# The third part of a three-way split moves from GpSimd to VectorE

### Which function is being tuned?

```python
y = jnp.einsum('bchw,kc->bkhw', x, w1) + b1[None, :, None, None]        # 256 -> 128 channels
y = jax.nn.relu(_bn_nchw(y, g1, be1))
y = lax.conv_general_dilated(y, w2, ..., feature_group_count=P)         # 3x3, 32 paths
y = y + b2[None, :, None, None]
y = jax.nn.relu(_bn_nchw(y, g2, be2))                                   # the squeeze stage ends here
y = y.reshape(B, P, H_DIM, Hh, Ww)
y = jnp.einsum('bphxy,pch->bpcxy', y, w3) + b3[None, :, :, None, None]  # the expand stage: 4 -> 256, each path
y = jax.nn.relu(_bn_paths(y, g3, be3))
s = jnp.sum(y, axis=1) + x
return _bn_nchw(s, g4, be4)
```

### What was edited?

GpSimd's loop over the loads goes away. VectorE makes the same subtraction instead, for load m - 1 ahead of the second chunk's centring of load m, and for the last load after all centrings. The semaphores that it waits on and counts up are the same.

```diff
             for part in y1:
                 nc.gpsimd.memset(part[:, :, :].rearrange("p a n -> p (a n)").bitcast(F32), 0.0).then_inc(s_zero, 1)
-            for n in range(NLOAD):
-                pool.wait_ge(s_p[1], n + 1)
-                nc.gpsimd.tensor_tensor(yp[:, n % 2, 2, :], rest[:, n % 2, :], yp[:, n % 2, 1, :], ALU.subtract).then_inc(s_p[2], 1)
...
+            def third_part(m):
+                dve.wait_ge(s_p[1], m + 1)
+                nc.vector.tensor_tensor(yp[:, m % 2, 2, :], rest[:, m % 2, :], yp[:, m % 2, 1, :],
+                                        ALU.subtract).then_inc(s_p[2], 1)
+
             for n in range(NFILL):
+                if n % 4 == 1 and n > 1:
+                    third_part(n // 4 - 1)
                 if n % 4 == 2:
                     subtract_first_part(n // 4)
                 if n >= 2:
                     dve.wait_ge(s_tp, n - 1)
                 nc.vector.tensor_scalar(cen[:, n % 2, :], y2[:, CHUNK * n:CHUNK * n + CHUNK], tiny[:, 11:12], None,
                                         ALU.subtract).then_inc(s_cen, 1)
+            third_part(NLOAD - 1)
```

### Where does the old version spend its time?

The page is one execution under the profiler, slowest core; times in us unless marked ns, Lnnn a source line. Parts: engine busy times, 40 slices in busy tenths (PEclk is TensorE's granted clock), DMA queues, the critical chain, the costliest instruction groups (busy, mean ns, idle before and its releaser), DMA issues. The chain is left out here.

```text
span 6128.0 us, 65574 instructions
## 1 busy us (share of the span) xinstructions
PE 5095.8 (83%) x18918; PEld 2697.3 (44%) x18918; DVE 4663.4 (76%) x9303; ACT 2865.1 (47%) x5259; POOL 3193.2 (52%) x2880
## 2 busy tenths in 40 slices
PE   5889888888888888888888878889897965787875
PEld 2343343433433433433433367767674751222222
DVE  3879789888788888788799957566674247898986
ACT  2545455555555555555555533333333243545544
POOL 3656566666566666566577601111101027888885
PEclk7999999999999999999999999999898998999997
DMA  8999999999999999999999931230304032111112
GB/s 277 393 393 401 386 381 404 381 379 410 370 393 409 385 378 409 373 388 398 380 396 405 380 104 55 83 106 33 132 3 163 1 83 58 52 37 50 39 48 110
DMA packets 508430, 1535.89 MB, mean 251 GB/s; under 512 B 53060, under 2 KB 121668, under 8 KB 504139
## 3 DMA queue, kind: packets, MB, share of 16 engines
q0 software_dynamic: 341760, 1243.27, 52.4%
q1 hardware_dynamic: 166314, 288.42, 14.3%
HBM read 1358.25 MB, written 166.16 MB: 249 GB/s over the span
## 5 line engine op out<-in xcount | busy, mean ns | idle before, releaser
L293 POOL DMA_INDIRECT patch<-table,idx x2304 | 2188.4, 950 | 1309.5 <-DVE blend L545 839.8
L437 PE MATMUL bank<-cols,wdc_sb 128*128 128x512 f32 x4608 | 2411.6, 606 | 51.7 <-ACT cols L319 44.9
L545 DVE SCALAR_TENSOR_TENSOR bank<-patch,wgt,bank 128x256 f32<-128x256 f32 x4608 | 1911.2, 482 | 523.2 <-ACT bank L310 487.2
L310 ACT ACTIVATE bank<-patch,wgt 128x256 f32<-128x256 f32 x2304 | 1017.3, 469 | 1540.1 <-DMA patch<-table,idx 1449.7
L424 PEld LDWEIGHTS bank<-ident,blend 128*128 128x128 f32 x4608 | 580.3, 143 | 1830.9 <-DVE blend L545 1194.7
L424 PE MATMUL bank<-ident,blend 128*128 128x128 f32 x4608 | 946.3, 288 | 430.7 <-DVE blend L545 425.8
L545 DVE SCALAR_TENSOR_TENSOR blend<-patch,wgt,bank 128x256 f32<-128x256 f32 x2304 | 996.0, 473 | 0.0
L1801 DVE SCALAR_TENSOR_TENSOR total<-vslot,total 128x1024 f32<-128x1024 f32 x672 | 772.7, 1213 | 115.1 <-PE vslot L1610 95.5
L1728 POOL TENSOR_TENSOR acc<-tmpg,acc 128x1024 f32<-128x1024 f32 x320 | 746.1, 2362 | 168.7 <-ACT tmpg L1687 168.5
L437 PEld LDWEIGHTS bank<-cols,wdc_sb 128*128 128x128 f32 x4608 | 710.1, 194 | 80.8 <-issue 79.5
L319 ACT ACTIVATE cols<-bank 128x512 f32<-128x512 f32 x1152 | 668.4, 580 | 88.9 <-PE bank L424 87.7
(11 more groups left out here) (220 smaller groups left out, 5524.1 us busy)
## 6 DMA issues: line engine op xcount, KB each, us to landing
table<-turned SPq DMA_DIRECT2D x256, 256.0 KB, 9.7
patch<-table,idx POOLq DMA_INDIRECT x2304, 14.0
raw<-kept SPq DMA_DIRECT2D x128, 256.0 KB, 6.1
x<-xr POOLq DMA_DIRECT2D x64, 512.0 KB, 4.1
yv<-parts SPq DMA_DIRECT2D x384, 64.0 KB
xin<-x SPq DMA_DIRECT2D x32, 512.0 KB, 13.4
xin<-raw SPq DMA_DIRECT2D x32, 512.0 KB, 17.9
xr<-raw SPq DMA_DIRECT2D x32, 512.0 KB, 5.4
```

The source lines that it names most:

```text
L293: nc.gpsimd.indirect_dma_start(out=patch[:, J % PRING, :], out_offset=None, in_=table[b], in_offset=bass.IndirectOffsetOnAxis(ap=idx[:, q ...
L310: nc.scalar.activation(acc[J % ARING], patch[:, J % PRING, 0:C], ACT.Copy, scale=wgt[:, q % 2, t, k, 0:1]).then_inc(s_mul, 1)
L437: mm = nc.tensor.matmul(obank[oh][:, :], wdc_sb[:, h, k, oh * P:(oh + 1) * P], cols[:, S % CRING, h, :], start=(k == 0 and h == 0), stop=( ...
L545: nc.vector.scalar_tensor_tensor(out=blend[:, (J + i) % BRING, :] if corner == 3 else so_far, in0=patch[:, (J + i) % PRING, corner * C:(co ...
```

### How long did it take before?

| | us |
|---|---|
| median of 3 runs | 6135.86 (6134.58 to 6137.6) |
| the profiled execution's own time | 6129.78 |
| its span | 6128.0 |
| VectorE busy in the span | 4663.4 (76%) |
| GpSimd busy in the span | 3193.2 (52%) |
| ScalarE busy in the span | 2865.1 (47%) |
| VectorE's `rest` of the first and of the last load start at | 4979.5 and 5039.6 |

### Faster or slower?

Change in run time: -0.18%.

Over 20 runs of each kernel the median went from 6133.5 to 6121.7 us; the ratio is 0.9982, with a 95% interval of 0.9975 to 0.9988, so the kernel is 0.18% faster, about 11 us.

What follows compares the result with a forecast made beforehand. VectorE, held up by GpSimd, was taken to set the loop's pace, then a loop of about 7.3 us a load. 9 us over seven loads plus about 0.5 behind: 6135.9 - 9.5 = 6126.4, say 6126.5 us, range 6119 to 6133.

Steps and rivals of the forecast that it cites:

- Main cause: In the squeeze stage's last loop, GpSimd's 4.08 us subtraction holds up one VectorE centring, 3.91 us against 0.49, without a semaphore.
- The sum of VectorE's work: Per load in that loop: centring 3.42 us shorter, added subtraction 2.28 us; VectorE alone gains 1.14 us, needing about 6.4 us.
- The new pace: Same loop: about 7.3 us a load in place of 8.59, 1.3 us less, over seven loads 9 us.
- The step that failed: Claimed the pace-setting loop: `rest` 2.28, second part 1.91, two kept chunks 1.22, next first part 1.90 us, back to `rest`.
- The tail: After the last load: third part's 2.28 us fits VectorE's 3.78 us idle; about 0.5 us more returns from the operation behind.
- The slower side: If GpSimd doesn't cause the long centring, VectorE carries 18.2 us more, kernel 6154 us; slower by over 0.2%: chance 0.05.

### Why was the prediction right, and where one step of it was not?

The prediction said 9.5 us faster (6126.5 us, range 6119 to 6133). The medians differ by 11.8 us, the ratio of 0.9982 stands for about 11 us, and the measured 6121.7 us lies in the range. Of the 4.8 us between forecast and measured time about half is the starting point (6135.9 us from three runs, where twenty give 6133.5), and about half is gain that the forecast did not count.

- **Main cause: GpSimd's subtraction held VectorE up, and without it VectorE has room for the third part.** The prediction read this from one centring of 3.91 us beside one of 0.49 us, inside GpSimd's 4.08 us. It holds: the 32 centrings went from 37.8 to 14.7 us in all. The run that shows that it was GpSimd's running, and not the lateness of the third part, let GpSimd do an equal subtraction into a scratch tile beside the changed kernel's own work: 6150.95 us in place of 6121.7, and 10.69 us a load in place of 7.20, with a centring of 4.29 us. With half that subtraction the held centring was 2.35 us and the pace 8.76 us.
- **The sum of VectorE's work.** It expected 3.42 us off one centring and 2.28 us on for the third part, 1.14 us a load. From the first to the last `rest` VectorE's busy time fell from 50.94 to 43.84 us (23.1 us less for centrings, 16.1 us more for seven third parts), about 1.0 us a load. The loop's gain is larger, 9.71 us, because VectorE's idle time there fell too, from 9.17 to 6.56 us. The third part now costs nothing: with it made by nobody the pace stays at 7.20 us.
- **The new pace.** It forecast about 7.3 us a load and got 7.20, 1.39 us less than 8.59 where it said 1.3. Seven loads give 9.71 us against 9 forecast.
- **The step that failed: why the pace stops there.** It named the loop from `rest` over the second part, two kept chunks and the next first part back to `rest`. With the second part cut from 1.91 to 1.06 us the pace was still 7.20 us, with the third part and without it. The loop that the trace shows goes from `rest` through the centring behind it, TensorE's two turned chunks and the second kept chunk to the first part, 2.74 + 1.99 + 0.53 + 1.94 = 7.20 us. That is read from the trace and was not tested by shortening it. In the changed kernel both ways end at nearly the same moment: ScalarE's two kept chunks take 1.23 us there, and 1.07 us where nothing holds the second one, so the named loop is the shorter one by an estimated 0.15 us only. That it gave nearly the right number for the pace was luck.
- **The tail.** It expected 0.5 us there and 2.28 us hidden in VectorE's 3.78 us of idle time. Measured: 25.67 to 25.18 us from the last `rest` to the next stage, 0.49 us less; the idle time shrank to 0.30 us in front of the same operation, and the operation after it from 1.46 to 0.34 us.
- **The slower side**, by which the long centring would not be GpSimd's doing and the kernel would take 6154 us, did not come: no centring is long without GpSimd.

### What carries over to other kernels?

When one instruction of a group takes eight times its fellows' time and no wait stands ahead of it, look at what the other engine did in that stretch: here 4.08 us of GpSimd work made VectorE pay 3.4 us on top of 0.49 us of its own, and taking over that work cost VectorE 2.29 us. Price such a move by the hold that goes away and by the waits that the new work can fill, and not by the busy times alone. When the pace after a change is to be forecast, go through every loop back to the same operation, those through the other engines (TensorE's program order here) among them; two loops of almost equal length can hide one another, and only shortening one of them tells them apart.

### What did the runs show of the hardware that was not expected?

- The hold works both ways, and the order of the starts decides, by hundredths of a microsecond. With VectorE's third part ahead by 0.05 us, a GpSimd subtraction of the size that took 4.08 us in the kernel before showed as 6.17 us; in the run with half the width GpSimd was ahead once, by 0.04 us, and VectorE's 2.29 us subtraction showed as 4.24 us. The held instruction is recorded as busy for all of that time, so a busy share doesn't show the hold.
- Moving a first part of 1.90 us ahead of two kept chunks slowed the pace from 7.20 to 8.14 us a load on average, although ScalarE did no more work: TensorE stood still for up to 2.11 us before a product of the chunk that came later. A load took 7.7 us where TensorE's granted clock stayed at 1.00, and 9.2 to 9.3 us in the three loads where it fell behind such a wait, to 0.81 to 0.82 on average over the load.
